# New positions for every side step of a fused attention, mixture-of-experts and RWKV kernel

### What does this kernel compute?

```python
x = x + attention(layernorm(x))          # causal, one head of 128
x = x + moe(layernorm(x))                # 32 experts of width 64, top 4, plus one shared of 128
x = x + rwkv(layernorm(x))               # time mixing (wkv scan), then channel mixing
x = x + moe(layernorm(x))                # the same weights again

# moe: an expert takes the first 2048 pairs that name it, in token order
scores = softmax(xf @ Wg); weights, indices = top_k(scores, 4)
out = (silu(xg @ W1[e]) * (xg @ W3[e]) @ W2[e]) * w[:, None]
z = silu(xf @ Ws1) * (xf @ Ws3) @ Ws2    # shared expert

# rwkv, time mixing: for each token
qq = max(pp, u + k); y = (exp(pp-qq)*aa + exp(u+k-qq)*v) / (exp(pp-qq)*bb + exp(u+k-qq))
# channel mixing: x + sigmoid(xr @ Wrec.T) * (square(relu(xk @ Wkey.T)) @ Wval.T)
```

### Which lines change?

The slots of nearly all steps are replaced by others, on all four engines, in all kinds of iterations and in the opening. No instruction is added or removed, and none changes its engine, its operands or its size. Where a tuple changes, the order of that step among the units and the other steps of its engine can change. The part of the diff that the prediction speaks of:

```diff
@@ TensorE: att_step @@
-                if slot == (20, 34, 0, 8)[mode]:
+                if slot == (18, 30, 1, 6)[mode]:
...
-                if slot == (24, 35, 0, 8)[mode]:
+                if slot == (20, 33, 1, 6)[mode]:
...
-                if slot == (27, 36, 0, 8)[mode]:
+                if slot == (30, 38, 1, 9)[mode]:
                     pe.wait_ge(sig["a_g"], n + 1)
                     scores(n, 0, (0, 1), (0, P))
...
-                if slot == (34, 42, 1, 15)[mode]:
+                if slot == (33, 41, 3, 10)[mode]:
                     probs(n, 0, 3)
-                if slot == (35, 42, 0, 16)[mode]:
+                if slot == (33, 41, 1, 17)[mode]:
                     scores(n, 1, (2,), (0,))
-                if slot == (37, 42, 4, 18)[mode]:
+                if slot == (34, 41, 3, 18)[mode]:
                     pe.wait_ge(sig["a_v"], n + 1)
...
-                if slot == (39, 45, 4, 18)[mode]:
+                if slot == (38, 43, 3, 25)[mode]:
                     probs(n, 1, 3)
-                if slot == (39, 46, 0, 18)[mode]:
+                if slot == (38, 43, 1, 26)[mode]:
                     scores(n, 2, (3,), (0,))
-                if slot == (40, 46, 6, 19)[mode]:
+                if slot == (41, 45, 3, 32)[mode]:
                     values(n, 1, (2,), (0,))
-                if slot == (46, 48, 8, 26)[mode]:
+                if slot == (44, 49, 3, 38)[mode]:
                     probs(n, 2, 4)
-                if slot == (48, 50, 8, 31)[mode]:
+                if slot == (47, 50, 3, 38)[mode]:
                     values(n, 2, (3,), (0,))
...
@@ TensorE: pro_step @@
-                if slot == (18, 27, 19, 29, 26, 33, 17, 9)[mode]:
+                if slot == (27, 25, 24, 31, 25, 31, 18, 9)[mode]:
...
-                if slot == (20, 29, 24, 32, 30, 37, 19, 17)[mode]:
+                if slot == (30, 27, 29, 33, 28, 34, 20, 23)[mode]:
...
-                if slot == (30, 40, 41, 47, 37, 45, 26, 22)[mode]:
+                if slot == (37, 39, 39, 46, 36, 43, 33, 28)[mode]:
...
-                if slot == (36, 44, 47, 49, 42, 47, 39, 30)[mode]:
+                if slot == (39, 44, 44, 49, 43, 48, 39, 36)[mode]:
...
@@ TensorE: spread_step, time_out, first_step @@
-                if slot == (34,)[0]:
+                if slot == (36,)[0]:
                     pe.wait_ge(sig["r_wT"], 1)
                     for p in range(SPREAD):
...
-                if slot == (11, 11, 7, 6)[mode]:
+                if slot == (5, 6, 4, 8)[mode]:
                     pe.wait_ge(sig["t_rw"], m + 1)
...
-                if slot == (17,)[0]:
+                if slot == (24,)[0]:
                     up_gate(0, 0)
                     up_linear(0, 0)
-                if slot == (25,)[0]:
+                if slot == (27,)[0]:
                     up_gate(0, 1)
...
@@ VectorE: att_step @@
-                if slot == (4, 1, 0, 6)[mode]:
+                if slot == (0, 7, 0, 1)[mode]:
                     if n < 2:
...
-                if slot == (10, 13, 0, 12)[mode]:
+                if slot == (10, 16, 0, 5)[mode]:
                     dve.wait_ge(sig["a_rstd"], n + 1)
...
-                if slot == (25, 36, 5, 26)[mode]:
+                if slot == (28, 36, 3, 18)[mode]:
                     row_max(n, 0, (0, 1), (0, P))
-                if slot == (35, 41, 7, 30)[mode]:
+                if slot == (32, 41, 6, 23)[mode]:
                     row_max(n, 1, (2,), (0,))
                     add_att(n, 0, (0, 1))
-                if slot == (37, 44, 9, 31)[mode]:
+                if slot == (37, 43, 7, 27)[mode]:
                     row_max(n, 2, (3,), (0,))
                     add_att(n, 1, (2,))
-                if slot == (48, 53, 17, 39)[mode]:
+                if slot == (46, 53, 8, 39)[mode]:
                     add_att(n, 2, (3,))
 
...
@@ VectorE: weights_step @@
                 if slot == (0,)[0]:
                     high_part(w1h[:, 0:PAIRS, :], w1, "in_w1")
+                if slot == (0,)[0]:
+                    low_part(w1l[:, first, :], w1[:, first, :], w1h[:, first, :], 1)
                 if slot == (3,)[0]:
-                    low_part(w1l[:, first, :], w1[:, first, :], w1h[:, first, :], 1)
-                if slot == (4,)[0]:
                     low_part(w1l[:, second, :], w1[:, second, :], w1h[:, second, :], 1)
-                if slot == (4,)[0]:
+                if slot == (3,)[0]:
                     high_part(w3h[:, 0:PAIRS, :], w3, "in_w3")
+                if slot == (7,)[0]:
+                    low_part(w3l[:, first, :], w3[:, first, :], w3h[:, first, :], 4)
+                if slot == (7,)[0]:
+                    low_part(w3l[:, second, :], w3[:, second, :], w3h[:, second, :], 4)
                 if slot == (12,)[0]:
-                    low_part(w3l[:, first, :], w3[:, first, :], w3h[:, first, :], 4)
-                if slot == (16,)[0]:
-                    low_part(w3l[:, second, :], w3[:, second, :], w3h[:, second, :], 4)
-                if slot == (25,)[0]:
                     high_part(w2h[:, 0:PAIRS, :], w2_stage, "in_w2")
-                if slot == (26,)[0]:
+                if slot == (15,)[0]:
                     low_part(w2l[:, first, :], w2_stage[:, first, :], w2h[:, first, :], 7)
-                if slot == (26,)[0]:
+                if slot == (19,)[0]:
                     low_part(w2l[:, second, :], w2_stage[:, second, :], w2h[:, second, :], 7)
-                if slot == (28,)[0]:
+                if slot == (20,)[0]:
                     high_part(w1h[:, PAIRS, :], mt[:, M_S1, :], "in_mt")
                     high_part(w3h[:, PAIRS, :], mt[:, M_S3, :], "in_mt")
                     high_part(w2h[:, PAIRS, :], mt[:, M_S2, :], "in_mt")
                     low_part(w1l[:, PAIRS, :], mt[:, M_S1, :], w1h[:, PAIRS, :], 10)
                     low_part(w3l[:, PAIRS, :], mt[:, M_S3, :], w3h[:, PAIRS, :], 11)
                     low_part(w2l[:, PAIRS, :], mt[:, M_S2, :], w2h[:, PAIRS, :], 12)
-                if slot == (35,)[0]:
+                if slot == (34,)[0]:
                     high_part(key_h[:, :], key_stage, "in_key")
                     low_part(key_l[:, :], key_stage, key_h[:, :], 16)
...
@@ VectorE: pro_step @@
-                if slot == (1, 16, 0, 11, 10, 9, 0, 22)[mode]:
+                if slot == (16, 11, 0, 11, 4, 5, 1, 9)[mode]:
...
-                if slot == (5, 20, 7, 24, 18, 15, 7, 22)[mode]:
+                if slot == (19, 21, 16, 23, 17, 15, 8, 15)[mode]:
                     dve.wait_ge(sig["r_rstd"], q + 1)
...
-                if slot == (16, 28, 24, 29, 28, 36, 20, 27)[mode]:
+                if slot == (30, 26, 27, 30, 25, 31, 19, 23)[mode]:
 
...
-                if slot == (18, 28, 27, 34, 30, 37, 20, 28)[mode]:
+                if slot == (30, 31, 31, 34, 29, 37, 19, 23)[mode]:
                     dve.wait_ge(sig["r_ex"], q + 1)
...
-                if slot == (19, 34, 34, 39, 31, 37, 20, 30)[mode]:
+                if slot == (31, 33, 35, 38, 32, 38, 25, 23)[mode]:
                     constants_set()
                     dve.wait_ge(sig["r_p"], q + 1)
...
-                if slot == (29, 40, 37, 43, 37, 42, 32, 34)[mode]:
+                if slot == (35, 40, 36, 43, 33, 44, 34, 26)[mode]:
...
@@ VectorE: time_finish, first_step @@
-                if slot == (42, 43, 2)[mode]:
+                if slot == (41, 40, 3)[mode]:
...
-                if slot == (44, 43, 5)[mode]:
+                if slot == (45, 45, 13)[mode]:
...
-                if slot == (46, 44, 7)[mode]:
+                if slot == (45, 47, 24)[mode]:
                     dve.wait_ge(sig["t_den"], m + 1)
                     invert(0)
-                if slot == (50, 51, 23)[mode]:
+                if slot == (52, 49, 43)[mode]:
                     invert(1)
-                if slot == (49, 50, 17)[mode]:
+                if slot == (51, 48, 42)[mode]:
                     invert(2)
                     invert(3)
-                if slot == (51, 53, 45)[mode]:
+                if slot == (53, 50, 45)[mode]:
                     dve.wait_ge(sig["t_ri"], T * m + T)
                     dve.wait_ge(sig["t_num"], m + 1)
...
-                if slot == (53, 53, 49)[mode]:
+                if slot == (53, 53, 45)[mode]:
...
-                if slot == (38,)[0]:
+                if slot == (35,)[0]:
                     open_gate(0, 0)
                     gate(0, 0)
-                if slot == (38,)[0]:
+                if slot == (36,)[0]:
                     open_gate(0, 1)
                     gate(0, 1)
...
@@ ScalarE: iteration @@
-                    if slot == (10, 10, 9, 11, 10, 9, 11, 11)[it.mode]:
+                    if slot == (11, 11, 11, 11, 7, 9, 11, 11)[it.mode]:
                         out_copy(g)
...
```

More of the change, by code:

```diff
@@ L500, in time_begin @@
                     pool.tensor_tensor(t_eb[:, 0, :], t_pp[:, 0:S], t_qq, ALU.subtract).then_inc(sig["t_b0"], 1)
-                if slot == (33, 36, 37)[mode]:
+                if slot == (34, 35, 40)[mode]:
```

(74 more changed lines are left out.)

43 lines of the change are left out of this document (21 added, 22 removed).

### What did one profiled run look like?

How to read it: one execution, slowest core, us unless ns; L and a number is a source line. 1 busy time by engine, 2 the same in 40 slices (tenths; PEclk the granted TensorE clock), 3 DMA queues, 4 the chain that set the end, 5 groups by cost and what they waited for, 6 DMA issues and landing times. The chain is left out here.

```text
span 835.9 us, 12771 instructions
## 1 busy us (share of the span) xinstructions
PE 808.8 (97%) x3876; PEld 605.3 (72%) x3876; DVE 666.4 (80%) x1539; ACT 570.1 (68%) x1033; POOL 601.8 (72%) x470
## 2 busy tenths in 40 slices
PE   7799999999999999999999999999999989999998
PEld 4577877667677676676778777787777757787785
DVE  6777777898898988988885879778787889777655
ACT  3587785877768768678475884758666775677553
POOL 2168777858857678488777887767787686967775
PEclk9999999999999999999999999999999999999999
DMA  9054433424254062450634506444355324516553
GB/s 319 22 127 105 102 85 72 100 62 106 52 104 114 16 145 59 102 130 1 138 84 100 127 25 144 95 98 101 72 132 112 72 63 91 116 33 135 121 114 72
DMA packets 47893, 80.75 MB, mean 97 GB/s; under 512 B 3280, under 2 KB 12624, under 8 KB 47440
## 3 DMA queue, kind: packets, MB, share of 16 engines
q1 hardware_dynamic: 47536, 79.72, 41.1%
q10 hardware_dynamic: 288, 0.20, 0.1%
HBM read 75.19 MB, written 4.72 MB: 96 GB/s over the span
## 5 line engine op out<-in xcount | busy, mean ns | idle before, releaser
L473 POOL TENSOR_TENSOR m_h<-m_v,m_wb 128x512 f32<-128x512 f32 x256 | 343.9, 1353 | 135.1 <-DVE m_v L1185 57.7
L563 ACT ACTIVATE m_th<-pa 128x512 f32<-128x512 f32 x240 | 142.2, 593 | 140.7 <-PE pa L827 132.2
L1185 DVE TENSOR_TENSOR m_v<-m_th,pb 128x512 f32<-128x512 f32 x224 | 151.1, 677 | 26.2 <-ACT m_th L563 10.7
L336 POOL TENSOR_TENSOR m_hl<-m_h,m_hh 128x512 fp32r<-128x512 f32 x85 | 118.4, 1393 | 55.8 <-ACT m_hh L725 55.7
L825 PE MATMUL pa<-m_xh,w1h 128*128 128x512 f32 x272 | 143.5, 528 | 2.3 <-DVE m_v L1188 2.0
L725 ACT ACTIVATE m_hh<-m_h 128x512 fp32r<-128x512 f32 x178 | 111.2, 625 | 26.9 <-POOL m_h L473 26.7
L825 PE MATMUL pb<-m_xh,w3h 128*128 128x512 f32 x272 | 113.5, 417 | 2.2 <-DVE m_v L1185 2.2
L336 DVE TENSOR_TENSOR m_hl<-m_h,m_hh 128x512 fp32r<-128x512 f32 x93 | 77.3, 832 | 44.6 <-ACT m_hh L725 44.5
L826 PE MATMUL pa<-m_xl,w1h 128*128 128x512 f32 x272 | 107.9, 397 | 0.0
L826 PE MATMUL pb<-m_xl,w3h 128*128 128x512 f32 x272 | 107.9, 397 | 0.0
L827 PE MATMUL pb<-m_xh,w3l 128*128 128x512 f32 x272 | 107.5, 395 | 0.0
(11 more groups left out here) (259 smaller groups left out, 1644.2 us busy)
## 6 DMA issues: line engine op xcount, KB each, us to landing
m_wb<-w_scratch SPq DMA_DIRECT2D x126, 512.0 KB, 6.8
x_sb<-in_x SPq DMA_DIRECT2D x8, 256.0 KB, 6.9
m_wb<-in_w SPq DMA_DIRECT2D x2, 1024.0 KB, 7.6
x_out<-x_sb SPq DMA_DIRECT2D x7, 256.0 KB, 7.0
u_scratch<-t_u SPq DMA_DIRECT2D x6, 256.0 KB, 2.6
t_u<-u_scratch SPq DMA_DIRECT2D x6, 256.0 KB, 2.9
f_kk<-in_w SPq DMA_DIRECT2D x1, 1024.0 KB, 10.6
w_scratch<-r_wT SPq DMA_DIRECT2D x16, 64.0 KB, 1.6
```

Of the source, the lines that this page charges most:

```text
L336: eng.tensor_tensor(m_hl[:, at, :], hidden(g, p), m_hh[:, at, :].bitcast(F32), ALU.subtract)\
L473: pool.tensor_tensor(hidden(g, p), gated(g, p), m_wb[:, p % (GRING * GP), :], ALU.mult).then_inc(sig["m_h"], 1)
L563: ins = act.activation(m_th[:, p % 2, :], pa[p % 2][:, :], ACT.Silu)
L1185: dve.tensor_tensor(gated(g, p), m_th[:, r, :], pb[r][:, :], ALU.mult).then_inc(sig["m_v"], 1)
```

### What were the times without the change?

| what | value |
| --- | --- |
| median of three runs | 838.2 us |
| profiled execution, its own time | 837.64 us |
| its span | 835.9 us |
| TensorE busy | 808.8 us, 97% |
| VectorE busy | 666.4 us, 80% |
| GpSimd busy | 601.8 us, 72% |
| ScalarE busy | 570.1 us, 68% |
| granted TensorE clock | 1.00 |
| HBM read, written | 75.19 MB, 4.72 MB |

### Faster or slower?

Change in run time: -0.49%.

The kernel after the change takes 834.11 us (median of ten runs, 833.25 to 837.24) against 838.3 us for the kernel before in the same runs: a ratio of 0.9951 with a 95% interval of 0.9938 to 0.9965. The profiled execution has a span of 831.6 us, 4.3 us shorter than before.

A forecast was written before the change was run, and what follows sets the result against it. The prediction took TensorE to bound the kernel, busy for 808.8 of 835.9 us. From 838.2 us it took 2.0 us for the opening and 0.5 us for the loop, giving 835.7 us, range 830.5 to 841.0 us.

The forecast's parts named there:

- the term for the opening: Opening, routing of sequence 0: most of 2.9 us of TensorE waits won, about 0.9 us given back, -2.0 us.
- the one for the loop: Loop: order matters at a 2.0 us gate wait, but steps come closer to their producers; together -0.5 us.
- TensorE sets the time: Whole kernel: TensorE bounds the time, being busy for 808.8 of 835.9 us.
- a new order can only win from its idle time, as no instruction is removed,: Whole kernel: reordering steps can only win from the 27.1 us in which TensorE idles, or add to them.
- The two waits of TensorE that it named: Opening: 1.7 us for the attention sum before expert counts, 1.2 us for the last turned probabilities before the spreading matmuls.
- one wait of 2.0 us: Loop: the single longest wait of an up product, 2.0 us for a gate, taken to show that order matters.
- the way to the slower side: Time mixing, eight sequences: tighter steps each hold TensorE some 0.7 us, 5.6 us more, 841.8 us; slower by over 0.2%: 0.24.

### Why was the prediction right in the total and wrong in its parts?

The kernel became 0.49% faster (834.11 us; 835.7 was forecast, with a range of 830.5 to 841.0). The main cause of the outcome is the new order inside the loop, which gains only where ScalarE's order goes with TensorE's and shortens TensorE's waits for it: with the new slots in the loop alone the kernel took 834.82 us against 839.02 (0.9949), the full gain, while TensorE's new slots alone in four iterations cost 20 us, and 19 us with VectorE's and GpSimd's beside them but ScalarE's old. Most of the gain is in the four iterations that carry attention and time mixing at once, which shrank by 2.9 us together; TensorE's idle time in them fell by 1.3 us (from 6.0 to 4.7), and the rest of the 2.9 us is time in which TensorE counts as busy. The total came out inside the range in part by luck: the term for the opening came to nothing and the one for the loop was far too small, and these two errors cancelled in part. Whether VectorE's and GpSimd's new slots are needed for the gain was not tested.

- **That TensorE sets the time** was right, as it is busy for 97% of the span before and after. **That a new order can only win from its idle time, as no instruction is removed,** was not. Its idle time fell from 27.1 to 25.1 us, and its busy time from 808.8 to 806.5 us with the same 3876 matmuls, so more than half of the gain lies in busy time. A part of that stands right behind waits: the wait of 0.43 us held the next matmul back by 0.59 us against the same pair without one. And ScalarE did lose 20 instructions, all of them table loads.
- **That the opening wins 2.0 us** is the step that failed. With the new slots of the opening alone the kernel took 840.75 us against 839.02, 0.18% slower. The two waits of TensorE that it named (1.7 us for the attention sum, 1.2 us for turned probabilities) did shrink, to nothing and to 0.7 us after the change, and the routing weights were spread 2.4 us earlier (39.80 us instead of 42.20). But the last attention product now stands behind the spreading, and the first product of unit 2 starts at 43.87 us instead of 43.51: the opening ended no earlier. With the new opening alone the last attention sum on VectorE came 1.05 us later than before, the statistics of iteration 0 still stood between it and the gate of unit 2, and TensorE waited for that gate for 2.50 us instead of 1.31, then had a granted clock of 0.50 for 2.8 us, which cost 1.2 us more. I had costed the waits on TensorE and not what the other engines must reach before unit 4. With iteration 0's new slots the two together lead by 1.3 us at iteration 1.
- **That the loop wins 0.5 us** had the right sign and was too small by a factor of eight: 4.2 us measured (839.02 to 834.82). I took TensorE as full in the loop, since it was busy for 99.95 of 100 us in one stretch, and counted one wait of 2.0 us, which hardly changed (1.7 us). The gain sits in other iterations: in the four with attention and time mixing, four short waits for ScalarE (0.2 to 0.7 us each) became two of 0.5 and 0.7 us, and in iteration 6 two of 0.4 us for VectorE went away. Some of the gain has no wait behind it: iteration 8, without a listed wait of TensorE in either trace, won 0.26 us, and why stays open.
- **That time mixing's output product, moved from slot 11 to slot 5, could hold TensorE** was the way to the slower side, put at 841.8 us, and it didn't happen: no wait of that product (L1030) is among TensorE's waits after the change. The danger was real elsewhere. With TensorE's new slots alone in four iterations the kernel took 859.59 us against 839.91: steps asked for 2 slots earlier than their producer had them cost over 4 us in each of the four iterations.
- **What the prediction did not see** is ScalarE's table loads: 62 before, 42 after, 1.28 us each. With 18 of them taken from the old order, around the routing's Exp, the kernel took 839.2 us against 839.02, no gain, so the number of loads is not the cause by itself. With 18 put back into the new order, by nine tiny activations that ask for them, it took 848.37 us, and its span was 13 us longer than after the change, so the new order can't stand with them. What stays open is the load ahead of time mixing's Exp: the change takes it away in the four iterations, where TensorE then no longer waits 0.4 us or more for the receptance behind it, and no run took that load alone.

The Trainium skill (ScalarE: Activation LUTs, section "Table sets: the hidden batching unit") says that exp and tanh share a set, so that running them in a row costs one load. The trace agrees: in iteration 3 after the change the receptance's Tanh (220.99 us) follows time mixing's Exp (220.02 us) without a load. The same page (section "What ACT_TABLE_LOAD costs") gives 1283 ns for the load, as here, and 2.66 us for a switch with the drain; here the load starts 0.02 us after the activation ahead of it ends and the next one starts 1.29 us after the load does (44.71, 44.73 and 46.02 us in the trace of before), so the measured 1.29 decides.

### What carries over to other kernels?

In a software pipeline that is full on one engine, price a move of steps by the pair of engines that meet at it: a consumer moved without its producer in four iterations cost 20 us here, where with all four engines' steps moved these iterations won 3. Count table loads per iteration whenever ScalarE's order changes, and ask whether its consumers have room for them; 18 fewer were worth nothing at the old slots, and 18 more cost 13 us at the new ones. Ask also which loads they are, since one right ahead of a result that TensorE waits for isn't the same as one elsewhere. A part that looks good by itself (the opening) has to be followed to the first wait behind it on every engine.

### What did the runs show of the hardware?

A wait of TensorE of 2.50 us was followed by 2.8 us at a granted clock of 0.50, the lower of its two levels (1.2 GHz), and the matmuls of 512 columns started 0.43 us apart instead of 0.23; behind the wait of 1.31 us at the same place before the change they started 0.23 us apart. The length of the wait doesn't decide it alone: in iteration 12, two waits of 1.67 and 2.29 us were followed by a granted clock of 0.57 over 3.4 us with the new slots in the loop alone, and by 1.00 after the full change. The Trainium skill (TensorE: Matmul & The Clock Gate, section "Wait — 56ns, not 53.3ns?") gives 426.7 and 215.7 ns for the two levels; the first agrees with the 0.43 us of the trace, the second is a little below its 0.23.

An engine that is idle for a third of the span can still be without room: ScalarE was busy for 65% after the change, and 23 us of table loads (18 of 1.28 us, with nine tiny activations) added to it made the span 13.0 us longer and TensorE's idle time 13.1 us (25.1 to 38.2).
